# First weight and rope loads moved into the load phase, the first norm put ahead of the rope tables, and layer 0's Wv and Wo joined in the tables phase

### What is the reference?

```python
def attn_layer(x, Wqkv, qs, ksc, Wo):            # 16 heads of 64
    q, k, v = jnp.split(x @ Wqkv, 3, -1)         # then split into heads
    q, k = l2norm(q) * qs, l2norm(k) * ksc
    q = q * cos * scale + rotate_half(q) * sin * scale
    k = k * cos * inv + rotate_half(k) * sin * inv
    return local_attention(q, k, v) @ Wo         # windows of 32
def ffn_layer(x, g, bln, W1, b1, W2, b2):
    a, gate = jnp.split(layernorm(x, g, bln) @ W1 + b1, 2, -1)
    return a * gelu(gate) @ W2 + b2
```

### Which lines change?

SyncE asks for the rope factors, the scales and layer 0's Wv, Wo, Wqk, W1 and W2 at the end of its load-phase issues, into buffers and semaphores that are now made before the load phase. The norm phase comes before the tables phase. The tables phase has a TensorE and a ScalarE program, which transpose layer 0's Wv and join it with Wo, into four PSUM banks; the main phase no longer does this for layer 0. Layer 0's part of the rope tables (`rl`) is still loaded at the start of the main phase.

```diff
@@ load_phase, SyncE
                 sp.dma_start(maskf[:, :, :], d["mask"]).then_inc(mask_in, 16)
+                first(sp)
@@ tensor_program
-    for half in range(2):
-        turn_weights(0, half)
-    for hq in range(4):
-        join_weights(0, hq)
     pe.matmul(ge, c.identb[:, :], c.mask[:, :, :].rearrange("p t k -> p (t k)"), start=True, stop=True)
@@ scalar_program
     act.wait_ge(s.offset_in, 2 * B)
-    for half in range(2):
-        take_weights(0, half)
-    for hq in range(4):
-        keep_weights(0, hq)
@@ sync_program
-            sp.dma_start(c.Wqk[stage % 2][:, :], ...)
+            if stage:
+                sp.dma_start(c.Wqk[stage % 2][:, :], ...)
...
-        if stage < DEPTH:
-            if stage:
-                sp.wait_ge(s.wvo_done, 4 * stage)
+        if 0 < stage < DEPTH:
+            sp.wait_ge(s.wvo_done, 4 * stage)
             sp.dma_start(c.Wv[:, :], ...)
             sp.dma_start(c.Wo[:, :, :], ...)
...
-            sp.dma_start(w1[:, :], ...)
...
+            if stage:
+                expand_in(sp, c, s, stage)
+def first_loads(sp, c, s, rope, qks, rope_in):
+    d = c.d
+    sp.dma_start(rope[:, :, :, :], d["rope"]).then_inc(rope_in, 16)
+    sp.dma_start(qks[:, 0, :], d["L0_ffn_q_scale"]...).then_inc(rope_in, 16)
+    sp.dma_start(qks[:, 1, :], d["L0_ffn_k_scale"]...).then_inc(rope_in, 16)
+    sp.dma_start(c.Wv[:, :], d["L0_ffn_Wqkv"][0, :, 2 * INNER:]).then_inc(s.stage_in, 16)
+    sp.dma_start(c.Wo[:, :, :], d["L0_ffn_Wo"][0]...).then_inc(s.stage_in, 16)
+    sp.dma_start(c.Wqk[0][:, :], d["L0_ffn_Wqkv"][0, :, 0:2 * INNER]).then_inc(s.weights_in[0], 16)
+    expand_in(sp, c, s, 0)
@@ tables_phase
+        turned, joined = ([ps(f"tb_{x}{i}", [P, 512]) for i in range(n)] for x, n in (("turned", 2), ("joined", 4)))
...
-                sp.dma_start(rope[:, :, :, :], d["rope"]).then_inc(rope_in, 16)
-                sp.dma_start(qks[:, 0, :], ...).then_inc(rope_in, 16)
-                sp.dma_start(qks[:, 1, :], ...).then_inc(rope_in, 16)
...
+            def _(pe):
+                pe.wait_ge(s.stage_in, 32)
+                for half in range(2):
+                    for k in range(HALF):
+                        pair = half * HALF + k
+                        last = pe.transpose(turned[half][:, k * P:(k + 1) * P], c.Wv[:, pair * P:(pair + 1) * P], c.ident[:, :])
+                    last.then_inc(s.wv_turned, 1)
+                pe.wait_ge(s.wv_ready, 2)
+                for hq in range(4):
+                    rows = slice(64 * (hq % 2), 64 * (hq % 2) + 64)
+                    for quad in range(QUADS):
+                        pair = 2 * quad + hq // 2
+                        last = pe.matmul(joined[hq][:, quad * P:(quad + 1) * P], c.WvT[rows, pair, :], c.Wo[rows, pair, :], start=True, stop=True)
+                    last.then_inc(s.wvo_done, 1)
+            def _(act):
+                ...  # copies turned to WvT and joined to Wvo[0]
@@ program
-            load_phase(nc, c, d)
-            tables_phase(nc, c, d)
-            norm_phase(nc, c, "an", c.X, c.xA)
-            main_phase(nc, c)
+            weight_buffers(c, sb)
+            s = MainSemaphores(sem)
...
+                load_phase(nc, c, d, lambda sp: first_loads(sp, c, s, rope, qks, rope_in))
+                norm_phase(nc, c, "an", c.X, c.xA)
+                tables_phase(nc, c, s, rope, qks, rope_in)
+            main_phase(nc, c, s)
```

More of the change, by code:

```diff
@@ L160, in scope, with load_phase @@
     return sb, ps, sem
-def load_phase(nc, c, d):
+def load_phase(nc, c, d, first):
     with ExitStack() as ctx:
@@ L1766, in sync_program @@
                 sp.wait_ge(s.k_done, 4 * SPAN * (stage - 1))
-            sp.dma_start(c.Wqk[stage % 2][:, :], c.d["L0_ffn_Wqkv"][layer, :, 0:2 * INNER]).then_inc(s.weights_in[stage % 2], 16)
+            if stage:
+                sp.dma_start(c.Wqk[stage % 2][:, :], c.d["L0_ffn_Wqkv"][layer, :, 0:2 * INNER]).then_inc(s.weights_in[stage % 2], 16)
             if stage >= 2:
@@ L1807, in sync_program, with weight_buffers, expand_in, tables_phase @@
         sp.wait_ge(s.v_fetched[b], 8 * FETCHED[-1])
-def tables_phase(nc, c, d):
+def weight_buffers(c, sb):
+    c.Wqk = [sb(f"Wqk{i}", [P, 2 * INNER]) for i in range(2)]
+    c.Wvo = [sb(f"Wvo{i}", [P, 4, QUADS * P]) for i in range(2)]
+    lent = [sb(f"lent{i}", [P, INNER]) for i in range(3)]
+    c.Wv, c.Wo, c.WvT = lent[0], *(a[:, :].rearrange("p (j n) -> p j n", n=P) for a in lent[1:])
+    c.Wg = lent[0][:, :].rearrange("p (g a n) -> p g a n", g=4, a=2)
+    c.W1 = [sb(f"W1{i}", [P, 2 * FF]) for i in range(2)]
+    c.W2 = [sb(f"W2{i}", [P, 3, P]) for i in range(2)]
+def expand_in(sp, c, s, stage):
+    layer = stage % DEPTH
+    w1, w2 = c.W1[stage % 2], c.W2[stage % 2]
+    w = FFC[2][1]
+    sp.dma_start(w1[:, :], c.d["L0_ffn_W1"][layer]).then_inc(s.expand_in[stage % 2], 16)
+    sp.dma_start(w2[:, 0:2, :], c.d["L0_ffn_W2"][layer, 0:256, :].rearrange("(j p) n -> p j n", p=P)).then_inc(s.expand_in[stage % 2], 16)
+    sp.dma_start(w2[0:w, 2, :], c.d["L0_ffn_W2"][layer, 256:FF, :]).then_inc(s.expand_in[stage % 2], 16)
+def first_loads(sp, c, s, rope, qks, rope_in):
+    d = c.d
+    sp.dma_start(rope[:, :, :, :], d["rope"]).then_inc(rope_in, 16)
+    sp.dma_start(qks[:, 0, :], d["L0_ffn_q_scale"].rearrange("l f -> (l f)").partition_broadcast(P)).then_inc(rope_in, 16)
+    sp.dma_start(qks[:, 1, :], d["L0_ffn_k_scale"].rearrange("l f -> (l f)").partition_broadcast(P)).then_inc(rope_in, 16)
+    sp.dma_start(c.Wv[:, :], d["L0_ffn_Wqkv"][0, :, 2 * INNER:]).then_inc(s.stage_in, 16)
+    sp.dma_start(c.Wo[:, :, :], d["L0_ffn_Wo"][0].rearrange("(j p) n -> p j n", p=P)).then_inc(s.stage_in, 16)
+    sp.dma_start(c.Wqk[0][:, :], d["L0_ffn_Wqkv"][0, :, 0:2 * INNER]).then_inc(s.weights_in[0], 16)
+    expand_in(sp, c, s, 0)
+def tables_phase(nc, c, s, rope, qks, rope_in):
     with ExitStack() as ctx:
         sb, ps, sem = scope(nc, ctx)
-        rope, qks = sb("rope", [P, 4, NT, DH]), sb("qks", [P, 4, DEPTH * DH])
         made = [sb(f"tables{i}", [P, 4, NT, DH]) for i in range(DEPTH)]
-        rope_in, swapped, multiplied, stored = sem("rope_in"), sem("tb_swapped"), sem("tb_multiplied"), sem("tb_stored")
+        swapped, multiplied, stored = sem("tb_swapped"), sem("tb_multiplied"), sem("tb_stored")
+        turned, joined = ([ps(f"tb_{x}{i}", [P, 512]) for i in range(n)] for x, n in (("turned", 2), ("joined", 4)))
         with nc.Block() as block:
@@ L1819, in _ @@
             def _(sp):
-                sp.dma_start(rope[:, :, :, :], d["rope"]).then_inc(rope_in, 16)
-                sp.dma_start(qks[:, 0, :], d["L0_ffn_q_scale"].rearrange("l f -> (l f)").partition_broadcast(P)).then_inc(rope_in, 16)
-                sp.dma_start(qks[:, 1, :], d["L0_ffn_k_scale"].rearrange("l f -> (l f)").partition_broadcast(P)).then_inc(rope_in, 16)
                 for layer in range(DEPTH):
@@ L1826, in _ @@
                 sp.wait_ge(stored, 16 * DEPTH)
+            @block.tensor
+            def _(pe):
[12 more added lines that the diff above has]
+                    last.then_inc(s.wvo_done, 1)
+            @block.scalar
+            def _(act):
+                for half in range(2):
+                    act.wait_ge(s.wv_turned, half + 1)
+                    act.copy(c.WvT[:, half * HALF:(half + 1) * HALF, :], turned[half][:, :].rearrange("p (k m) -> p k m", m=P)).then_inc(s.wv_ready, 1)
+                for hq in range(4):
+                    act.wait_ge(s.wvo_done, hq + 1)
+                    act.copy(c.Wvo[0][:, hq, :], joined[hq][:, :]).then_inc(s.wvo_ready, 1)
             @block.vector
@@ L1840, in _, with main_phase @@
                                           ALU.mult).then_inc(multiplied, 1)
-def main_phase(nc, c):
+def main_phase(nc, c, s):
     with ExitStack() as ctx:
@@ L1849, in main_phase @@
         c.rl = [sb(f"rl{i}", [P, 4, SPAN * DH]) for i in range(2)]
[L1850 to L1854, removed]
         c.vg, c.vs = ([sb(f"{x}{i}", [P, n * P]) for i in range(2)] for x, n in (("vg", 2 * B), ("vs", 3 * B)))
-        c.W1 = [sb(f"W1{i}", [P, 2 * FF]) for i in range(2)]
-        c.W2 = [sb(f"W2{i}", [P, 3, P]) for i in range(2)]
         c.xq = [sb(f"xq{i}", [P, P]) for i in range(4)]
@@ L1881, in main_phase @@
         c.bank = ps("banks", [P, 8 * 512])
-        s = MainSemaphores(sem)
         with nc.Block() as block:
@@ L2318, in program @@
             c.mask = sb("mask", [P, NT, KEYS], BF16)
-            load_phase(nc, c, d)
-            tables_phase(nc, c, d)
-            norm_phase(nc, c, "an", c.X, c.xA)
-            main_phase(nc, c)
+            weight_buffers(c, sb)
+            s = MainSemaphores(sem)
+            with ExitStack() as ctx3:
+                sb, ps, sem = scope(nc, ctx3)
+                rope, qks, rope_in = sb("rope", [P, 4, NT, DH]), sb("qks", [P, 4, DEPTH * DH]), sem("rope_in")
+                load_phase(nc, c, d, lambda sp: first_loads(sp, c, s, rope, qks, rope_in))
```

(3 more changed lines are left out.)

### What does the profiler show before the change?

One profiled execution on the slowest core, in us unless ns is written; L12 is line 12 of the kernel. 1 busy time (PEld: TensorE's weight loads), 2 busy tenths in 40 slices (PEclk: granted clock), 3 DMA queues, 4 the chain that ended last, 5 costly groups with the idle time before them and its releaser, 6 DMA issues. The chain is left out here.

```text
span 5567.7 us, 142026 instructions
## 1 busy us (share of the span) xinstructions
PE 5125.2 (92%) x51507; PEld 3368.9 (61%) x51508; DVE 4521.1 (81%) x15132; ACT 2971.0 (53%) x7179; POOL 2370.0 (43%) x2224
## 2 busy tenths in 40 slices
PE   4999999999999999998999999999998999997778
PEld 2555555666666676666666676666665555554353
DVE  4888888888888888888888888888888888885837
ACT  2666666555555555554555555555545666664030
POOL 2666666443333334333333333333335666662000
PEclk6999999999999999999999999999999999998888
DMA  3111101100000000000000000000000000000000
GB/s 118 34 37 33 36 12 42 32 18 18 14 18 17 15 17 15 26 6 20 5 26 13 19 18 18 14 18 19 13 18 22 26 30 30 30 7 11 2 0 18
DMA packets 106580, 123.22 MB, mean 22 GB/s; under 512 B 55014, under 2 KB 87480, under 8 KB 98872
## 3 DMA queue, kind: packets, MB, share of 16 engines
q1 hardware_dynamic: 105788, 114.34, 6.5%
q10 hardware_dynamic: 124, 0.03, 0.0%
HBM read 91.28 MB, written 23.07 MB: 21 GB/s over the span
## 5 line engine op out<-in xcount | busy, mean ns | idle before, releaser
L1610 POOL TENSOR_TENSOR t<-t 128x1024 f32<-128x1024 f32 x192 | 453.7, 2363 | 987.5 <-DVE t L959 987.5
L533 PE MATMUL banks<-h,lent 128*128 128x64 f32 (+11 forms) x6144 | 861.2, 277 | 0.4 <-DVE banks L908 0.4
L607 PE MATMUL banks<-Wvo,xq 128*32 128x512 f32 x6144 | 820.4, 605 | 6.1 <-ACT Vw L1313 2.0
L1603 POOL TENSOR_TENSOR t<-t 128x1024 f32<-128x1024 f32 x192 | 454.1, 2365 | 811.5 <-DVE t L959 811.5
L533 PEld LDWEIGHTS banks<-h,lent 128*128 128x128 f32 x6144 | 777.7, 194 | 2.0 <-DVE banks L908 0.7
L530 PEld LDWEIGHTS banks<-h,lent 128*128 128x128 f32 x2048 | 326.8, 191 | 508.5 <-DVE h L940 455.0
L1313 ACT COPY Vw<-banks 128x512 f32<-128x512 f32 x768 | 450.9, 587 | 315.4 <-PE banks L607 303.9
L1236 ACT ACTIVATE ge<-banks 128x2 f32<-128x2 f32 x1024 | 175.9, 172 | 827.0 <-PE banks L530 815.5
L954 DVE TENSOR_TENSOR t<-banks,rl 128x1024 f32<-128x1024 f32 x384 | 468.6, 1220 | 109.5 <-ACT sq L1268 66.6
L1618 POOL TENSOR_TENSOR t<-t,rnorm 128x1024 f32<-128x1024 f32 x192 | 365.9, 1906 | 375.8 <-DVE rnorm L111 369.0
L530 PE MATMUL banks<-h,lent 128*128 128x64 f32 (+7 forms) x2048 | 408.4, 281 | 120.5 <-DVE h L940 117.4
(11 more groups left out here) (314 smaller groups left out, 10588.5 us busy)
## 6 DMA issues: line engine op xcount, KB each, us to landing
Wqk<-in_L_ffn_Wqkv SPq DMA_DIRECT2D x24, 1024.0 KB, 5.1
Wvo<-wvo_kept SPq DMA_DIRECT2D x18, 1024.0 KB, 4.9
rl<-tables SPq DMA_DIRECT2D x24, 512.0 KB, 3.6
W<-in_L_ffn_W SPq DMA_DIRECT2D x24, 341.0 KB
tables<-tables SPq DMA_DIRECT2D x6, 1024.0 KB
wvo_kept<-Wvo SPq DMA_DIRECT2D x6, 1024.0 KB, 5.2
v_kept<-Vw SPq DMA_DIRECT2D x24, 256.0 KB, 2.5
Vw<-v_kept SPq DMA_DIRECT2D x24, 256.0 KB, 2.6
```

The source lines that it names most:

```text
L533: last = pe.matmul(ending(sb, to, 6, n, gate), c.Wg[:, gate + 1, 1, :], h.to_broadcast([P, n, B]), start=False, stop=True, skip_group_chec ...
L607: last = pe.matmul(vp[WIN * hq:WIN * hq + WIN, :], c.xq[n % 4][:, WIN * w:WIN * w + WIN], c.Wvo[stage % 2][:, hq, :], start=True, stop=True)
L1603: pool.tensor_tensor(t1, t1, t2[:, :], ALU.add).then_inc(s.q_sum, 1)
L1610: pool.tensor_tensor(t1, t1, t2[:, :], ALU.add).then_inc(s.k_sum, 1)
```

### How long did it take before?

| what | value |
|---|---|
| time, median of 3 runs | 5558.66 us (5558.52 to 5566.41) |
| the profiled execution's own time | 5569.78 us |
| span of its trace | 5567.7 us |
| mean granted TensorE clock | 0.968 of full speed |
| busy share: TensorE, VectorE, ScalarE, GpSimd | 92%, 81%, 53%, 43% |

### What was predicted before the run?

The prediction took a chain of phases over the first 82 us as the path shortened, feeding a pipeline of mutually waiting steps. Savings of 5.7 and 14.7 us (20.4), less 1 and 1, gave 18.4 us: 5540 us, range 5531 to 5550.

### What happened to the run time?

Run time stayed within half a per cent, down by 0.34%.

| | before | after |
|---|---|---|
| time, median of 8 runs each | 5560.57 us (5558.52 to 5566.41) | 5543.76 us (5537.99 to 5547.21) |
| the profiled execution's own time | 5569.78 us | 5545.35 us |
| span of its trace | 5567.7 us | 5543.6 us |

The ratio is 0.9966 with a 95% interval of 0.9957 to 0.9976: the kernel is faster by 16.8 us of the medians, about 0.3%.

The account below looks back on a forecast made before the run.

Parts of the forecast that it names:

- The tables phase loses its wait of 5.7 us for rope and scales: Start of the tables phase, 15.39 to 21.09 us: VectorE's wait goes when the loads are asked for in the load phase.
- The swap of the two phases: Norm and tables phases, before the main phase: swapping their order was said to cost nothing by itself.
- The head of the main phase becomes 14.7 us shorter: Main phase start to first q projection, 24.8 us: the projection would wait about 10 us for `xq` instead, saving about 14.7.
- The added loads delay the short vectors on which the load phase ends, 1 us: End of the load phase: added loads share the DMA engines with the short vectors, put at 1 us against the gain.
- The low clock lasts longer into the pipeline, 1 us: Start of the pipeline: without the joins just before the projections, the low clock may last longer, 1 us more.
- The gain is carried to the end one for one: Pipeline after the first 82 us: steps wait on each other, so time gained at its entrance reaches the end in full.

### Why was the prediction right, and which term was off?

The main cause of the measured 16.8 us is that the head of the main phase no longer waits for layer 0's weights to land and be joined. The first q projection, TensorE's first multiplication of a tile with the query weights, came 24.8 us after the phase started and now comes 10.2 us after it: 14.6 us. About 9.5 us of that is the wait for Wo and 5 us the join work. This was shown by putting only the joins back into the main phase: the wait was gone, the first projection came 15.3 us after the start of the phase, and the kernel took 5548.7 us beside 5562.6 for the kernel before. A further 5.2 us come from the tables and norm phases, which no longer wait for the rope factors and scales, and 2.6 us are paid in the load phase.

Point by point:

- *The tables phase loses its wait of 5.7 us for rope and scales.* Right: VectorE starts with the phase, and tables and norm together are 5.2 us shorter. The swap of the two phases was called free, and is: with the old order the first projection came within 0.4 us of the same place.
- *The head of the main phase becomes 14.7 us shorter; what is left is GpSimd's clearing of buffers and its writing of the first tile's input, `xq`.* Right: 14.6 us, and TensorE's wait of 9.2 us before the projection ends on `xq`.
- *The added loads delay the short vectors on which the load phase ends, 1 us.* This is the mis-sized term: 2.6 us. TensorE waited until 16.49 us for the last vector where it had it at 11.63, 4.9 us later. The forecast also took it that the load phase ended on the vectors; in the kernel before it ended on ScalarE's copies, which ran until 14.7 us, so the first part of the delay cost nothing and the rest came out as the 2.6 us. With the six weight loads moved from the load phase to the norm phase the vector was there by 12.63, the load phase ended at 15.4 us again, and the first projection came 2.6 us earlier. The Trainium skill, "DMA: Bandwidth & Descriptors", section "Issuing engines are not separate DMA queues", says that DMAs started from different engines run on the same 16 DMA engines and interleave. The trace agrees that they share: ScalarE's vector of 0.5 KB, asked for at 10.36 us in both kernels, was there 1.3 us later alone and 6.1 us later behind SyncE's loads. It does not show the vector slipping through between them, since 2.4 MB moved (10.2 to 16.6 us, at 372 GB/s) before TensorE had it.
- *The low clock lasts longer into the pipeline, 1 us.* Too much: the granted clock over the first 58 us of the pipeline is 0.76 instead of 0.79, yet the lead over the kernel before is 17.16 us at the first projection and 17.0 us 34 us later, so 0.15 us were lost. That the clock there hangs on the joins is not borne out either: over as long a stretch it was 0.88 with the joins put back right before the projections, and 0.79 and 0.91 in two variants that had them beside the tables. TensorE sat idle for 17 of the 58 us in both kernels, which may have taken up the slower matmuls; no run shows that apart.
- *The gain is carried to the end one for one.* Supported: the lead was 17.0 us near 100 us and 17.7 near 2980 us, and the medians moved by 16.8 us. The variants that reach the first projection 10.5, 12.4, 17.1 and 19.8 us early measured 12.5, 13.9, 20.2 and 17.8 us by the medians, each with an interval of 5 to 8 us either way.

The errors offset each other partly. Of the 18.4 us forecast, 1.6 went to the load phase, 0.5 to the tables and norm phases and 0.1 to the head of the main phase, and 0.85 came back because the clock cost less: 17.0 us reached the pipeline. That the sum came within 1.6 us of the medians is partly luck, as their interval runs from 13 to 24 us; the single terms are tested by the traces alone. The forecast time of 5540 us lay 3.8 us under the measured one, and 1.9 of that is the median of the kernel before, which came from three runs then and from eight now.

### What carries over to other kernels?

Where phases stand behind barriers, read for each phase which wait ends last at its start and at its end; a load asked for in an earlier phase gives back the wait at the start, but here its bytes were then paid for by the small transfers that the earlier phase needed before it could end. Put bulk loads into a phase whose own DMA is idle (here the norm phase, 16 us with a DMA share of 0.00), and not ahead of short vectors or beside table stores: the six weight loads cost 2.6 us in the load phase, 3.6 us in the tables phase and no visible time in the norm phase. For a gain of 0.3%, follow it through the trace by the same instruction in both kernels and take the time from medians, because single executions of the kernel before lay up to 19 us apart (5553.7 to 5572.8), more than the gain.

### What was not expected of the hardware?

Stretches of low clock turned up far into a TensorE-bound loop, in one execution and not in another, and shifted everything behind them. In the profile of the kernel before, 1270 matmuls took 138.0 us at a mean granted clock of 0.96, where the same ones took 132.7 us at 1.00 in that of the changed kernel. Within it, from 3397 to 3403 us, the clock was 0.50, the lower of the two levels (1.2 and 2.4 GHz), while TensorE was busy all of the time. In a variant, 12 us at a mean clock of 0.57, most of them at the lower level, came after 58 us at 1.00 in which TensorE was busy for 55.8, and took 4.9 us. The rows don't say why the clock fell there; what they show is that a single such stretch can make two profiles of the same loop differ by about 5 us.

The DMA engines moved 384 GB/s between 6.8 and 11.6 us of the changed kernel, at a share of 1.02 by the profile, where the kernel before moved 3 GB/s (the kernel before first):

```profile
6.80:11.60 4.80, 3.65 (x16) 3.27 (x16) 0.00 (x0) 0.94 (x1) 0.00 (x0) 1.00 0.02 3
```

```profile
6.80:11.60 4.80, 3.59 (x16) 3.27 (x16) 0.00 (x0) 0.94 (x1) 0.00 (x0) 1.00 1.02 384
```

The load phase held time for bulk loads, except that its last, smallest transfers had to pass among them.
